# Joining gathered neighbour rows by a tree of two-operand operations instead of one reduction

## The edit

`reduce_slots` no longer calls `tensor_reduce` over a strided view. It joins the upper half of the remaining slots into the lower half with `tensor_tensor`, in place in `gathered`, until two are left; those two are joined into `near_max` (first part of a tile), or each of the remaining ones in turn is joined into the result (further parts). For sums the order of the additions is another one.

```diff
-        near_part = sb("near_part", [64, D], fp32)
...
             near, at = near_max[s % MB], G_AT[s]
             for n, rows in SLOTS[s]:
-                part = gathered[0:rows, at:at + n, :].rearrange("p k d -> p d k")
-                if at == G_AT[s]:
-                    v(nc.vector.tensor_reduce(near[:, :], part, AX.X, op))
-                elif n == 1:
-                    v(nc.vector.tensor_tensor(near[0:rows, :], near[0:rows, :], gathered[0:rows, at, :], op))
+                first = at == G_AT[s]
+                left = n
+                while left > 2:
+                    half = left // 2
+                    v(nc.vector.tensor_tensor(gathered[0:rows, at:at + half, :], gathered[0:rows, at:at + half, :],
+                                              gathered[0:rows, at + left - half:at + left, :], op))
+                    v.wait()
+                    left -= half
+                if first:
+                    v(nc.vector.tensor_tensor(near[:, :], gathered[:, at, :], gathered[:, at + 1, :], op))
                 else:
-                    v(nc.vector.tensor_reduce(near_part[0:rows, :], part, AX.X, op))
-                    v.wait()
-                    v(nc.vector.tensor_tensor(near[0:rows, :], near[0:rows, :], near_part[0:rows, :], op))
+                    for k in range(left):
+                        v(nc.vector.tensor_tensor(near[0:rows, :], near[0:rows, :], gathered[0:rows, at + k, :], op))
+                        if k < left - 1:
+                            v.wait()
                 v.wait()
                 at += n
```

## The computation

```python
# layer 0, in chunks of 128 rows
masked = jnp.where(mask[:, :, None], x[None, :, :], neg)
m = jnp.max(masked, axis=1)
out = jnp.where(has_nbr[:, None], m, 0)
x = layernorm(x + out)
# layer 1
def layer(h, w_self, w_neigh):
    neigh = A @ h
    return relu(h @ w_self.T + neigh @ w_neigh.T)
x = layernorm(x + layer(layer(x, w_self_0, w_neigh_0), w_self_1, w_neigh_1))
```

## Where the time went without the edit

| | |
|---|---|
| time, median of 3 runs | 2065.13 us (2064.76 to 2070.95) |
| profiled execution: its time | 2058.68 us |
| profiled execution: span | 2057.0 us |
| PE busy | 1307.0 us (64%) |
| DVE busy | 1183.2 us (58%) |
| POOL busy | 1206.5 us (59%) |
| ACT busy | 716.4 us (35%) |
| granted TensorE clock, mean | 0.786 |

### One profiled run, no edit

The page is one execution under the profiler, slowest core; times in us unless marked ns, Lnnn a source line. Parts: engine busy times, 40 slices in busy tenths (PEclk is TensorE's granted clock), DMA queues, the critical chain, the costliest instruction groups (busy, mean ns, idle before and its releaser), DMA issues. The chain is left out here.

```text
span 2057.0 us, 26890 instructions
## 1 busy us (share of the span) xinstructions
PE 1307.0 (64%) x8840; PEld 633.6 (31%) x8840; DVE 1183.2 (58%) x3029; ACT 716.4 (35%) x1275; POOL 1206.5 (59%) x1251
## 2 busy tenths in 40 slices
PE   4666663443444435434107979998698699999972
PEld 2333331221221212212103434443355344444431
DVE  3587986875866857857965252433343355434235
ACT  6888856565464654554500000000011100000006
POOL 0016677767757667577577774277177177477102
PEclk8777776655665756667658989999899899999985
DMA  8999996787777777758322121111134211111004
GB/s 357 378 361 386 386 374 230 296 324 290 263 310 277 281 289 277 308 215 306 119 53 57 49 65 33 52 41 49 48 93 111 57 36 47 40 40 48 22 23 141
DMA packets 86251, 366.83 MB, mean 178 GB/s; under 512 B 37696, under 2 KB 57792, under 8 KB 77952
## 3 DMA queue, kind: packets, MB, share of 16 engines
q1 hardware_dynamic: 43840, 281.55, 34.7%
q0 software_dynamic: 42304, 84.09, 14.4%
HBM read 345.64 MB, written 19.92 MB: 178 GB/s over the span
## 5 line engine op out<-in xcount | busy, mean ns | idle before, releaser
L588 POOL DMA_INDIRECT sb_gathered<-in_x,sb_lists x648 | 650.7, 1004 | 243.7 <-issue 194.9
L481 ACT ACTIVATE sb_deg_junk<-sb_adj_rows,sb_deg_bias 128x1024 fp8e4<-128x1024 int32 x512 | 580.2, 1135 | 84.6 <-DMA sb_adj_rows<-in_adj 81.4
L439 PE MATMUL ps_bank<-sb_adj_rows,sb_row_pack 128*128 128x512 fp8e4 x1024 | 344.9, 508 | 372.3 <-DMA sb_adj_rows<-in_adj 260.2
L196 PE MATMUL ps_bank<-sb_adj_rows,sb_feat_hi 128*128 128x512 fp8e4 x1536 | 402.1, 385 | 80.5 <-DVE sb_adj_rows L164 59.7
L196 PE MATMUL ps_bank<-sb_adj_rows,sb_feat_lo 128*128 128x512 fp8e4 x1536 | 400.2, 384 | 0.0
L249 DVE TENSOR_REDUCE sb_near_max<-sb_gathered 128x128 f32<-128x1664 f32 (+3 forms) x96 | 188.1, 1960 | 193.3 <-DMA sb_gathered<-layer_out,sb_sum_at 85.5
L439 PEld LDWEIGHTS ps_bank<-sb_adj_rows,sb_row_pack 128*128 128x128 bf16 x1024 | 119.3, 121 | 578.6 <-issue 531.5
L164 DVE TENSOR_SCALAR sb_adj_rows<-sb_adj_t_bits 128x1024 uint16<-128x1024 uint16 x384 | 142.8, 438 | 245.1 <-PE ps_bank L196 238.5
L196 PEld LDWEIGHTS ps_bank<-sb_adj_rows,sb_feat_hi 128*128 128x128 f16 x1536 | 151.0, 99 | 270.4 <-issue 80.3
L196 PEld LDWEIGHTS ps_bank<-sb_adj_rows,sb_feat_lo 128*128 128x128 f16 x1536 | 151.7, 99 | 186.4 <-issue 8.7
L272 POOL DMA_INDIRECT sb_gathered<-hidden_product,sb_sum_at x162 | 167.5, 1034 | 59.3 <-issue 48.8
(11 more groups left out here) (150 smaller groups left out, 1265.8 us busy)
## 6 DMA issues: line engine op xcount, KB each, us to landing
sb_adj_rows<-in_adj SPq DMA_DIRECT2D x64, 4096.0 KB, 13.5
sb_gathered<-in_x,sb_lists POOLq DMA_INDIRECT x648
sb_x1c<-layer_out SPq DMA_DIRECT2D x32, 256.0 KB, 3.0
sb_m_nat<-neighbour_max POOLq DMA_DIRECT2D x8, 512.0 KB
layer_out<-sb_m_nat POOLq DMA_DIRECT2D x8, 512.0 KB, 8.3
out<-sb_hid POOLq DMA_DIRECT2D x16, 256.0 KB, 2.7
sb_gathered<-layer_out,sb_sum_at POOLq DMA_INDIRECT x162, 2.6
sb_gathered<-hidden_product,sb_sum_at POOLq DMA_INDIRECT x162, 2.6
```

What stands on the lines that cost most here:

```text
L196: last = nc.tensor.matmul(bank[part % 2 * SB + g][:, :], feat[:, u * ST + k, :], open_bits[n % OB][:, k, BPB * g:BPB * (g + 1), :].bitcast ...
L439: last = nc.tensor.matmul(pw[t % WORD_BANKS], row_pack[:, k, :], by_word[:, k, :, 0], start=(k == 0), stop=(k == WB - 1))
L481: a(nc.scalar.activation(deg_junk[c % 2][:, :], adj_rows[t % 2][:, c * DP:(c + 1) * DP], ACT.Square, bias=deg_bias[:, :], accum_out=deg_pa ...
L588: pool.indirect_dma_start(gathered[0:rows, G_AT[s] + k, :], None, x, bass.IndirectOffsetOnAxis(ap=lists[par][0:rows, s, k:k + 1], axis=0), ...
```

## Expected

No engine was taken as full; GpSimd and VectorE, waiting for each other, set the pace. Of at most 26 us saved in the maxima two thirds counted, 17 us, and nothing for the sums: 2048 us, from 2032 to 2063.

## Timing with the edit

Faster: a run takes 1.4% less time than it did.

The changed kernel took 2036.8 us (median of 4 runs, 2029.92 to 2042.51), the kernel before 2064.95 us beside it: a ratio of 0.9857, with a 95% interval of 0.9821 to 0.9892. The profiled execution's span went from 2057.0 to 2034.0 us.

What follows compares the result with a forecast made beforehand.

Steps and rivals of the forecast that it cites:

- the period of a group: In the adjacency-streaming stage, GpSimd and VectorE were said to hold each other up in a loop of some 135 us a group.
- The cost of the operations: On VectorE, a reduction costs about 160 ns plus 1.69 ns an element, a join 153 plus 1.05; 44 us saved over twelve rounds.
- the sums of layer 1: Four rounds of sums run beside a TensorE busy for the whole of 1700 to 1800 us; nothing was counted for them.
- the share of the maxima that was counted as gain: Of eight rounds of maxima, some seven lie in the loop, 26 us at most; two thirds, 17 us, were counted.
- The way to a slower end that was named: Joins lengthen 648 gathers beside them by 0.05 us each: 32 us, less 17 saved, about 2080 us; chance of slower 0.06.

## Review

### Why the prediction was right on the time and wrong on the cause

**The main cause.** VectorE works through groups 0 to 2 in straight code and through groups 3 to 7 in a hardware loop. The kernel became 28 us faster (2064.95 to 2036.8) chiefly because the longer code in front of that loop moved it by 33 instructions. Before, VectorE idled 6.1 to 6.6 us at each of the loop's four turns, 25.5 us in all, and waited for nothing that the profile shows; after, 0.8 to 0.9 us a turn. With the reductions kept and the loop moved by 33 idle instructions (semaphore increments), the kernel took 2038.0 us against 2062.1, and the four groups that hold these turns took 21.9 us less. With the joins kept and the loop put back to an equivalent place, 256 instructions from the old one, it took 2052.9 us against 2060.9. So, in medians:

| | loop's turn idles | loop's turn does not |
|---|---|---|
| reductions | 2062.1 (before); 2060.4 (moved by 256) | 2038.0 (moved by 33) |
| joins | 2052.9 (moved by 256 in all) | 2036.8 (the change) |

The kernel before took 2065.0 us beside the change, 2062.1 us beside the move by 33 and 2060.9 us beside the two moves by 256. The move is worth 24 us with reductions and 16 with joins. The joins are worth 8 us where the turn idles. Where it does not, the ratios to the kernel before, 0.9857 and 0.9884, have intervals that overlap, so that what the joins add is not told apart from nothing; the period of a group, 138.6 without and 137.5 us with them, gives 1.1 us a group.

That the idle time is the loading of instructions is shown by the profile's instruction queue: 70 to 73 packets in every run with the idle turns, 50 and 51 in both without, about five more for each turn. The traces also give their times. The idle time lies behind the taken branch at the loop's end: in the kernel before the first branch ends at 511.3 us and the loop's first instruction follows at 517.0. Inside each of the 20 such waits, in the five traces that have them, a packet of that queue began 1.9 to 2.0 us ahead of the loop's first instruction (here at 515.0); in the eight turns of the other two traces, where the first instruction follows 0.2 to 0.3 us behind the branch, none did.

The Trainium skill, Runtime: NRT & Kernel Launch, Instruction fetch mechanics, says that instructions are fetched in blocks of 256, that most engines hold two of them, and that a taken branch to a target outside must wait for a fetch. The trace agrees: a shift by 256 changed nothing (ratio 0.9995) and one by 33 took the idle time away. An estimate by that page: the loop of before, 346 instructions long, touches three blocks and the moved one two; no run here looked at the block borders themselves.

**The cost of the operations was right.** It was put at 160 ns and 1.69 ns an element for a reduction, 153 ns and 1.05 ns for a join, 3.7 us a round and 44 us of VectorE in all; the traces give 51.9 us less busy time, some 43.6 us net of the gaps between 252 more instructions. The Trainium skill, VectorE: DVE Perf Modes, section The perf-mode tier table, puts both operations in fp32 into the same lowest mode, which does not tell them apart. Here the measurement decides: a join of 768 elements took 955 ns and a strided reduction of 768 took 1463. Whether the stride or the operation makes the difference, no run shows.

**That the sums of layer 1 give nothing was right.** Joins in them alone took 16.1 us of busy time from VectorE and gave a ratio of 1.0002 (0.9990 to 1.0014).

**The time was met by luck.** The forecast was 2048 us, from 2032 to 2063, all of its 17 us of gain from the joins. The time came out inside, on the side of a larger gain, but with the loop's turn as it was the joins gave 8 us; the rest is the moved loop, which the prediction did not have.

**The step that failed is the share of the maxima that was counted as gain.** The joins were to save 3.7 us in each of some seven rounds of maxima, 26 us, of which two thirds, 17 us, were to reach the kernel's time. With the loop at an equivalent place the joins alone gave 8.0 us (ratio 0.9965, 0.9951 to 0.9978). The profiles place all of it in the four groups between the copies of the degrees that GpSimd makes once a group: those took 565.75 us with joins and the idle turn, against 576.45 with the reductions of before and 578.71 with the reductions moved by 256, so 2.7 or 3.2 us a group in these single executions; the second pair idles alike at the turns (28.4 and 27.5 us, before 25.5). The copy that opens the four groups came no earlier (428.7 against 428.3 us before), and from the one that closes them to TensorE's first product of layer 1 it took 89.0 us against 88.6. By these marks four rounds paid and not seven.

Without the idle turn only 1.1 us a group are left. The waits over four groups (us in total, times, longest), GpSimd's and VectorE's, first with reductions and the loop moved by 33, then with the joins of the change, show where the rest went:

```profile
POOL sb_gathered L588 <- issue: 96.9, 318, 0.3
POOL sb_gathered L588 <- DVEq L779: 28.7, 6, 7.1
DVE sb_has_near L768 <- DMA sb_gathered<-in_x,sb_lists: 74.9, 4, 18.9
DVE sb_near_max L249 <- DMA sb_gathered<-in_x,sb_lists: 14.6, 4, 4.1
```
```profile
POOL sb_gathered L593 <- issue: 104.1, 319, 7.2
POOL sb_gathered L593 <- DVEq L782: 12.8, 3, 5.0
DVE sb_has_near L771 <- DMA sb_gathered<-in_x,sb_lists: 77.0, 4, 23.5
DVE sb_gathered L250 <- DMA sb_gathered<-in_x,sb_lists: 20.7, 7, 4.8
```

VectorE is busy for 15.2 us less in the four groups (416.62 to 401.39), but waits 8.2 us more for gathers (89.5 to 97.7). GpSimd, which makes the gathers, idles 10.0 us less (147.0 to 137.1), 2.5 us a group, and is busy for 5.5 us more (407.49 to 413.04), 1.4 us a group; 1.1 us remain. Only 12.8 of its 550.1 us are still waits of its gathers for VectorE, so GpSimd is near to being the limit.

One wait in these rows needs care. GpSimd's own loop turns once in the four groups, and the first gather behind that turn waits some 7 us with and without joins; the profile names VectorE for it in the one trace and nothing in the other:

```profile
713.34 1.06 POOL L588 DMA_INDIRECT sb_gathered<-in_x,sb_lists  x1 [6.91 <-DVEq L779]
```
```profile
713.11 1.06 POOL L593 DMA_INDIRECT sb_gathered<-in_x,sb_lists  x1 [7.20 <-issue]
```

In both traces GpSimd's loop has branched (at 706.6 and 706.1 us) and the next instruction follows at 711.9 and 712.1 us, so most of this wait is GpSimd's own turn, and some 7 us of the fall from 28.7 to 12.8 us are a change of name.

**The way to a slower end that was named, gathers made longer by two-operand joins, is real but small.** It was put at 0.05 us on each of 648 gathers; their mean rose from 1004 to 1014 ns, 6.4 us in all, while the stores of maxima rose from 1041 to 1069 ns. It goes with the joins and not with the loop's place: with reductions and the loop moved by 33 the gathers took 1005 ns, with joins and the idle turn 1014; and with joins in the sums of layer 1 alone, the sums' gathers rose (1000 to 1018 ns) while those of the maxima stayed at 1007. The Trainium skill, GPSIMD Engine Reference, section Specifications, names contention of GpSimd with VectorE instructions that have two inputs in SBUF; the trace agrees in direction, and no run separates this from another effect of the joins.

**What was not asked.** The prediction took the period of a group, put at some 135 us (144 in the steady groups), as work and waits between two engines. VectorE's row of 25.5 us without a releaser in four waits, just at the loop's turn, stood in the trace of before and has no part in it; nor was it asked what 33 more instructions ahead of a loop do to it.

### What to carry to other kernels

Where a change alters the number of instructions ahead of or in a hardware loop, compare the idle time at the loop's turns in both traces, and run the kernel before with its loop moved by as many idle instructions: here that alone gave 24 us, where the whole change gave 28. A saving on one engine of a pair that wait for each other can come back as longer waits for the other: here some 3.6 us of VectorE a group became 1.1 us of time where the loop's turn did not idle. A wait that the profile puts down to the other engine can be the engine's own turn of a loop, so look at the branch too. A wait of a few us with no releaser that comes once per turn is a cost to look for before any operation is rewritten.

### What the runs showed of the hardware

- A turn of VectorE's loop, 346 or 367 instructions long, cost 6.1 to 8.0 us of idle time or 0.8 to 0.9 us, by the place of the loop in the instruction stream: a move by 33 instructions switched it, one by 256 did not. In each slow turn a packet of the instruction queue moved behind the branch; in the quick ones none did.
- 223 semaphore increments in a row held VectorE's first instruction back from 13.87 to 22.53 us, one every 0.09 us; spread over waits, 256 of them cost nothing that could be measured (ratio 0.9995, 0.9981 to 1.0010).
- GpSimd's indirect transfers ran longer beside joins than beside reductions, wherever the loop lay: over four groups a gather took 1009 and 1011 ns with joins, 1001 and 1002 with reductions, the scatter of a list 1031 and 1016 ns with joins, 976 and 975 with reductions.
